# A causal attention and expert layer: another order in the prologue, filler matmuls, maxima in two halves, an earlier load of the last values

## The edit

Five parts. The low halves of row tiles 2 and 3 are made by GpSimd instead of VectorE. In the prologue ScalarE, VectorE and TensorE take their work in another order: the scales of the key weights are turned and spread one fill later, the statistics and the deviations of the second sequence come later, and its tiles 4 to 7 are split and turned one fill later. TensorE runs 34 filler matmuls of the identity into a bank that is not in use yet, around its first turns and spreads. In the attention loop the maximum of a group's weights is taken in two halves, the first one a step earlier, and the two are joined by one more operation; the loads count on a semaphore for each half. The stacked values of the last item are loaded ahead of the first transpose of that item instead of behind it.

```diff
--- before.py
+++ after.py
@@ -126,6 +126,7 @@
         cundo = sb("cundo", [P, COLS], F32)
         abf = sb("abf", [P, NE], BF16)
         amx = sb("amx", [P, 1], F32)
+        half_max = sb("half_max", [P, 2], F32)
         diag = sb("diag", [P, NE], BF16)
         rowmax = sb("rowmax", [P, QT, CT], F32)
         negmax = sb("negmax", [P, QT, CT], F32)
@@ -252,7 +253,7 @@
         first_wv_loaded = [sem(f"first_wv_loaded{i}") for i in range(2)]
         we_loaded = [sem(f"we_loaded{e}") for e in range(NE)]
         be_loaded = sem("be_loaded")
-        group_loaded = sem("group_loaded")
+        group_loaded = [sem(f"group_loaded{i}") for i in range(2)]
         stored = sem("stored")
         consts = sem("consts")
         dve_chain = sem("dve_chain")
@@ -318,8 +319,11 @@
         def tile_at(first, b):
             return {2 * QT * (b - 1) + first + i: b * QT + i for i in range(QT)}
 
-        HI_AT, LOW_AT, TURN_AT, COPY_AT, ROW_AT = ({f: t for b in range(1, B) for f, t in tile_at(first, b).items()}
-                                                  for first in (3, 4, 5, 6, 5))
+        def tiles_at(first, first_1):
+            return {f: t for b in range(1, B) for f, t in tile_at(first_1 if b == 1 else first, b).items()}
+
+        HI_AT, LOW_AT, TURN_AT, COPY_AT, ROW_AT = (tiles_at(*firsts)
+                                                  for firsts in ((3, 4), (4, 5), (5, 6), (6, 6), (5, 6)))
 
         def q_turn(n):
 
@@ -410,11 +414,11 @@
 
             def load_group_q(g, r):
                 sp.dma_start(stage_w.rearrange("p (k c) -> p k c", k=KT)[:, r, :],
-                             wq_v[:, r, g * 512:(g + 1) * 512]).then_inc(group_loaded, 16)
+                             wq_v[:, r, g * 512:(g + 1) * 512]).then_inc(group_loaded[r // 2], 16)
 
             def load_group_o(g, r):
                 sp.dma_start(stage_w.rearrange("p (r n) -> p r n", r=R)[:, r, :],
-                             wo_v[:, g * R + r, :]).then_inc(group_loaded, 16)
+                             wo_v[:, g * R + r, :]).then_inc(group_loaded[r // 2], 16)
 
             def load_k(it):
                 sp.dma_start(kT[it % 2].rearrange("p s c -> p (s c)"),
@@ -481,9 +485,12 @@
                     sp.wait_ge(wq_ready, R * (g + 1))
                     for r in range(2):
                         load_group_o(g, 2 * (at - O_LOAD + 1) + r)
+                if n // QT + 1 == NIT - 1 and n % QT == 3:
+                    sp.wait_ge(o_filled, n - 3)
+                    load_stack(NIT - 1)
                 if is_step(n + 1):
                     transpose_p(n + 1)
-                if n % QT == 3 and n > 3 and n // QT + 1 < NIT:
+                if n % QT == 3 and n > 3 and n // QT + 1 < NIT - 1:
                     sp.wait_ge(o_filled, n - 3)
                     load_stack(n // QT + 1)
             for b in range(B - 1):
@@ -553,7 +560,21 @@
                     w = wv[1][:, i]
                     subtract_scaled(src[:, i, :], w[:, LO, :], w[:, HI, :], KV_COL[m], wkv_ready[1])
 
-            for t in range(NT):
+            def low(t):
+
+                pool.wait_ge(xn_done, t + 1)
+                pool.wait_ge(xhi_done, t + 1)
+                pool.wait_ge(xlo_done, t)
+                pool.tensor_tensor(xs[:, t % 4, LO, :], xn[:, t % 2, :], xs[:, t % 4, HI, :],
+                                   ALU.subtract).then_inc(xlo_done, 1)
+
+            for t in range(3):
+                normalise(t)
+            low(2)
+            normalise(3)
+            low(3)
+            pool.wait_ge(xlo_done, QT)
+            for t in range(QT, NT):
                 normalise(t)
             for m in (2, 3):
                 for i in range(4):
@@ -736,21 +757,25 @@
                 x_high(t)
             copy_xt(0)
             x_high(3)
-            copy_xt(1)
             for i in range(4):
                 kv_piece_hi(0, i)
+            copy_xt(1)
             copy_xt(2)
-            copy_xt(3)
             for f in range(FILLS_KV):
                 kv_high(f)
-                if f in (2, 10, 18):
+                if f == 0:
+                    copy_xt(3)
+                if f in (3, 10, 18):
+                    if f == 3:
+                        kv_piece_hi(1, 2)
+                        kv_piece_hi(1, 3)
                     deviations(f // 8 + 1)
                 if f == 2:
+                    kv_piece_hi(1, 0)
+                    kv_piece_hi(1, 1)
+                if f == 3:
                     act.activation(wg[:, :, HI, :], wg32[:, :, :], ACT.Copy,
                                    scale=cscale[:, WG:WG + 1]).then_inc(wghi_done, 1)
-                if f in (2, 3):
-                    kv_piece_hi(1, 2 * f - 4)
-                    kv_piece_hi(1, 2 * f - 3)
                 if f in HI_AT:
                     x_high(HI_AT[f])
                 if f in COPY_AT:
@@ -1054,11 +1079,8 @@
             spread_mask(FOR_V0)
             low(1)
             spread_reduce(FOR_V0, few)
-            low(2)
             spread_scales(FOR_V0, few).then_inc(a_scaled, 1)
-            kv_piece_lo(0, 0)
-            low(3)
-            for i in range(1, 4):
+            for i in range(4):
                 kv_piece_lo(0, i)
             kv_max(1)
             gate_max()
@@ -1069,13 +1091,13 @@
                     spread_reduce(FOR_K0, few)
                 if f == 1:
                     spread_scales(FOR_K0, few).then_inc(a_scaled, 1)
-                if f in (0, 1, 8, 9, 16, 17):
-                    stats(f // 8 + 1, f % 8)
-                if f in (2, 10, 18):
-                    inverse(f // 8 + 1)
                 if f in (2, 3):
                     kv_piece_lo(1, 2 * f - 4)
                     kv_piece_lo(1, 2 * f - 3)
+                if f in (0, 2, 8, 9, 16, 17):
+                    stats(f // 8 + 1, 1 if f == 2 else f % 8)
+                if f in (3, 10, 18):
+                    inverse(f // 8 + 1)
                 if f in LOW_AT:
                     low(LOW_AT[f])
                 if f == 5:
@@ -1139,9 +1161,13 @@
                                          in1=be[:, bass.ds(e, 1), :].rearrange("p e n -> p (e n)"),
                                          op0=ALU.mult, op1=ALU.add).then_inc(y_out, 1)
 
-            def group_max(g, col, turn):
-                dve.wait_ge(group_loaded, 16 * R * (2 * g + turn + 1))
-                link(dve.tensor_reduce(cmax[:, col:col + 1], stage_w, AX_X, ALU.max, apply_absolute_value=True))
+            def group_max(g, col, turn, half):
+                dve.wait_ge(group_loaded[half], 16 * (R // 2) * (2 * g + turn + 1))
+                ins = dve.tensor_reduce(half_max[:, half:half + 1], stage_w[:, half * 1024:(half + 1) * 1024], AX_X,
+                                        ALU.max, apply_absolute_value=True)
+                if half:
+                    link(ins)
+                    link(dve.tensor_tensor(cmax[:, col:col + 1], half_max[:, 0:1], half_max[:, 1:2], ALU.max))
 
             def group_q_scales(g, bank):
                 link(spread_scales(for_q(g), bank))
@@ -1170,7 +1196,8 @@
             for i in range(NS):
                 expert_out(i)
                 if i == 2:
-                    group_max(0, WQ[0], 0)
+                    group_max(0, WQ[0], 0, 0)
+                    group_max(0, WQ[0], 0, 1)
                 if i == 3:
                     spread_mask(for_q(0))
                 if i == 6:
@@ -1180,7 +1207,8 @@
                 if i in (11, 12, 13, 14):
                     first_q_lo(i - 11)
                 if i == 18:
-                    group_max(0, WO[0], 1)
+                    group_max(0, WO[0], 1, 0)
+                    group_max(0, WO[0], 1, 1)
                 if i == 19:
                     spread_mask(for_o(0))
                 if i == 22:
@@ -1286,11 +1314,15 @@
                     p_low(n + 1)
                 if is_step(n + 2):
                     inverse_sums(n + 2)
+                if at == Q_MAX - 1:
+                    group_max(g, WQ[g], 0, 0)
+                if at == O_MAX - 1:
+                    group_max(g, WO[g], 1, 0)
                 if at == Q_MAX:
-                    group_max(g, WQ[g], 0)
+                    group_max(g, WQ[g], 0, 1)
                     spread_mask(for_q(g))
                 if at == O_MAX:
-                    group_max(g, WO[g], 1)
+                    group_max(g, WO[g], 1, 1)
                     spread_mask(for_o(g))
 
         @block.tensor
@@ -1393,18 +1425,29 @@
                 ins.then_inc(xg_filled, 1)
 
             pe.wait_ge(consts, 8)
+            def keep_busy(n):
+
+                for _ in range(n):
+                    pe.matmul(kvb[KVB - 1][:, :], ident[:, :], ident[:, :].unsqueeze(1).broadcast_to([P, 4, P]),
+                              start=True, stop=True)
+
+            keep_busy(20)
             turn_x(0)
+            keep_busy(4)
             spread_turn(FOR_V0, few)
+            keep_busy(2)
+            spread_all(FOR_V0, few)
             turn_x(1)
-            spread_all(FOR_V0, few)
```

(6 more changed lines are left out.)

## What the kernel has to compute

```python
xn = _layernorm(x)
# attention
q = (xn @ w_q).reshape(B, S, Hkv, g, D); k = (xn @ w_k).reshape(B, S, Hkv, D); v = (xn @ w_v).reshape(B, S, Hkv, D)
scores = jnp.einsum('bqhgd,bkhd->bhgqk', q, k) * scale
scores = jnp.where(causal, scores, -jnp.inf)
attn = jnp.einsum('bhgqk,bkhd->bqhgd', softmax(scores), v).reshape(B, S, Hq * D) @ w_o
# experts
_, top_idx = jax.lax.top_k(xn @ W_gate + b_gate, 2)
y_all = relu(jnp.einsum('bsd,edh->bseh', xn, W_e) + b_e)
ffn = jnp.take_along_axis(y_all, top_idx[..., None], axis=2).mean(axis=2)
out = x + attn + ffn
```

## Where the time went without the edit

| | us |
|---|---|
| median of 3 runs (1371.3 to 1373.3) | 1373.3 |
| the profiled execution, its own time | 1373.35 |
| its span in the trace | 1371.5 |
| TensorE matmuls busy (98%) | 1339.4 |
| VectorE busy (75%) | 1028.5 |
| ScalarE busy (63%) | 861.3 |
| GpSimd busy (25%) | 342.0 |

### Its profile

One profiled execution on the slowest core, in us unless ns is written; L12 is line 12 of the kernel. 1 busy time (PEld: TensorE's weight loads), 2 busy tenths in 40 slices (PEclk: granted clock), 3 DMA queues, 4 the chain that ended last, 5 costly groups with the idle time before them and its releaser, 6 DMA issues.

```text
span 1371.5 us, 23474 instructions
## 1 busy us (share of the span) xinstructions
PE 1339.4 (98%) x7847; PEld 689.1 (50%) x7847; DVE 1028.5 (75%) x3038; ACT 861.3 (63%) x2063; POOL 342.0 (25%) x307
## 2 busy tenths in 40 slices
PE   5999999999999999999999999999999999999998
PEld 2554444554454555555555555455555555555544
DVE  7678743333889878888789897879778787877774
ACT  5562535554776767676766667676767676767663
POOL 2155612331042503151314232232303030303000
PEclk9999999999999999999999999999999999999999
DMA  6895256652667666676767675747565656655657
GB/s 225 274 291 185 95 157 211 203 175 67 139 130 146 138 119 138 126 160 119 149 106 157 125 162 100 153 100 160 107 146 114 116 115 124 129 114 105 115 110 206
DMA packets 428118, 199.22 MB, mean 145 GB/s; under 512 B 369184, under 2 KB 385568, under 8 KB 427872
## 3 DMA queue, kind: packets, MB, share of 16 engines
q1 hardware_dynamic: 422320, 179.11, 56.8%
q0 software_dynamic: 5680, 18.62, 5.1%
HBM read 78.40 MB, written 35.39 MB: 83 GB/s over the span
## 4 chain that ended last, share of the span: by engine, by line
PE 85%; DVE 11%; DMA 1%; ACT 1%; issue 1%; SPq 1%; DVEq 0%
PE gen L1302 29%; PE sco L1302 22%; PE outb L1302 14%; PE att L1515 12%; PE sco L1331 4%; DVE low_half L1247 3%; DVE high_half L1207 2%; PE gen L1331 1%; DVE cmax L1144 1%; DVE acc L1238 1%; PE att L1391 1%; DVE low_half L1225 1%; ACT high_half L807 1%; DVE low_half L1220 1%; DMA yrows<-high_half 1%
## 5 line engine op out<-in xcount | busy, mean ns | idle before, releaser
L807 ACT ACTIVATE high_half<-high_half,negmax,score_scale 128x160 f32<-128x160 f32 (+15 forms) x512 | 307.3, 601 | 193.1 <-DVE negmax L1213 193.0
L1207 DVE CUSTOM_DVE_ANT_0 high_half<-sco,causal 128x160 f32<-128x160 f32 (+15 forms) x512 | 197.7, 437 | 163.0 <-PE sco L1302 162.4
L835 ACT ACTIVATE low_half<-high_half,rinv 128x160 f16<-128x160 f32 (+15 forms) x512 | 224.7, 510 | 97.5 <-DVE rinv L1267 96.5
L1247 DVE SCALAR_TENSOR_TENSOR low_half<-high_half,rinv,low_half 128x32 f16<-128x32 f32 (+12 forms) x608 | 275.5, 516 | 0.0
L1302 PE MATMUL gen<-xt,high_half 128*128 128x512 f16 x1116 | 255.9, 379 | 0.0
L534 POOL TENSOR_SCALAR high_half<-high_half,cscale 128x512 f32<-128x512 f32 x64 | 100.3, 1567 | 554.5 <-ACT high_half L779 282.0
L1302 PE MATMUL gen<-high_half,low_half 128*128 128x512 f16 x1020 | 233.9, 379 | 0.0
L1515 PE MATMUL att<-low_half,high_half 128*128 128x512 f16 (+2 forms) x1344 | 210.2, 304 | 2.7 <-DMA high_half<-vrows 2.7
L1302 PE MATMUL sco<-high_half,low_half 128*128 128x32 f16 (+15 forms) x1536 | 201.8, 279 | 7.3 <-DVE rowmax L1207 7.2
L1515 PEld LDWEIGHTS att<-low_half,high_half 128*128 128x128 f16 x1344 | 126.5, 98 | 106.0 <-issue 4.4
L1302 PEld LDWEIGHTS gen<-xt,high_half 128*128 128x128 f16 x1116 | 108.1, 98 | 118.8
(11 more groups left out here) (155 smaller groups left out, 1415.8 us busy)
## 6 DMA issues: line engine op xcount, KB each, us to landing
yrows<-high_half SPq DMA_DIRECT2D x39, 256.0 KB, 2.8
vrows<-high_half SPq DMA_DIRECT2D x32, 256.0 KB, 3.3
krows<-high_half SPq DMA_DIRECT2D x32, 256.0 KB, 2.2
high_half<-in_L_attn_w_q_dram SPq DMA_DIRECT2D x32, 256.0 KB, 3.4
high_half<-krows SPq DMA_DIRECT2D x32, 256.0 KB, 3.1
high_half<-vrows SPq DMA_DIRECT2D x32, 256.0 KB, 3.4
high_half<-in_L_attn_w_o_dram SPq DMA_DIRECT2D x32, 256.0 KB, 3.5
low_half<-in_L_ffn_W_e_dram SPq DMA_DIRECT2D x6, 1024.0 KB, 8.0
```

The source lines that it names most:

```text
L807: last = act.activation(row, row, ACT.Exp, bias=negmax[:, i, c:c + 1], scale=score_scale[:, (it // B) % 2:(it // B) % 2 + 1], accum_out=ro ...
L835: last = act.activation(ps_split[i][:, HI, c, 0:w], pr[i][:, at:at + w], ACT.Copy, scale=rinv[:, i, c:c + 1])
L1207: ins = dve.tensor_tensor_reduce(pr[i][:, a:a + w], sco[score_bank(f)][:, at:at + w], causal[:, S - w:S], 1.0, LOWEST, ALU.add, ALU.max, r ...
L1247: return dve.scalar_tensor_tensor(out=dst, in0=pr[i][:, at + src:at + src + n], scalar=rinv[:, i, c:c + 1], in1=p[:, HI, c, src:src + n], ...
```

## On the chip

Run time stayed within half a per cent, down by 0.23%.

The changed kernel takes 1370.4 us (median of 22 runs, 1367.4 to 1373.8) against 1373.2 us before (22 runs): a ratio of 0.9977, with a 95% interval of 0.9970 to 0.9983, or about 3.2 us (0.0023 x 1373.2); the two medians differ by 2.7 us. The forecast was 8 us. The profiled execution of the changed kernel took 1367.4 us, the shortest of its 22 runs, and its span is 6.0 us shorter than the one before; so the pair of traces shows nearly twice what the runs show, and both have to be explained.

A forecast was written before the change was run, and what follows sets the result against it. TensorE, busy 98% of the span, was taken to bound the kernel. Prologue 3.2, group maxima 3.5 and tail 2.0 sum to 8.7 us, taken as 8 for interplay: 1365.3 us expected, between 1361.0 and 1370.5.

The forecast's parts named there:

- The prologue was to save 3.2 us: Prologue: fillers and two low halves moved to GpSimd end the first fill earlier; key matmuls start near 28.3 us, not 31.50.
- the shift reaches the end: After the prologue: TensorE has hardly a wait after the key matmuls' earlier start, so the 3.2 us saved carry through.
- The maxima in two halves were to save 3.5 of 6.8 us of waits: Attention loop: halving takes about 0.9 us off the late step at each of seven TensorE waits; 6 at most, 3.5 counted.
- one stretch with 1.18 us of idle time: Attention loop, at 550.78: VectorE's idle time in the step before, given as an example of where halving the maximum pays.
- The earlier load of the last stacked values was to save 2 us: Tail: issuing the last item's stacked values ahead of the transpose removes TensorE's wait of 2.69 us; 2 us counted.
- only 0.7 us would be given back: Tail: the next transpose still takes 5.02 us to issue and may give back 0.7 us of the removed wait.

## Afterwards

### Why the forecast had the direction and not the size

The change made the kernel 3.2 us faster (ratio 0.9977, 0.9970 to 0.9983); 8 us were forecast. The measured 1370.4 us lies just inside the stated range of 1361.0 to 1370.5 us, but its terms didn't come out as forecast. **The main cause of the gain is the prologue: with it alone the kernel measured 0.9981 (0.9972 to 0.9990), about 2.6 us, which is most of what the whole change gives.** Its filler matmuls are needed for that: with them left out and all else kept, the kernel measured 0.9999 (0.9987 to 1.0012). The other two parts, from which 5.5 us were expected, add some 0.5 us together by these ratios, which the intervals don't tell from nothing. The steps that failed are the sizes of these two parts, the halved maxima first of all.

- *The prologue was to save 3.2 us, with key matmuls at 28.3 us.* Right up to that point: they start at 28.53 us instead of 31.50 us. Both the fillers and the order carry it in the traces: without the filler matmuls the first twelve matmuls take 4.84 us, and the key matmuls start at 30.05 us. The small step that failed is "the shift reaches the end". Row tile 7 was put one fill later, its low half fell behind the next sequence's statistics on VectorE, and TensorE loses 0.6 us waiting for it; 2.36 us arrive at the third expert tile, 0.84 us without the fillers. From there the shift held in the traces.
- *The maxima in two halves were to save 3.5 of 6.8 us of waits.* This is the term that was mis-sized most. In five traces with halves the attention loop, from the bias of the fifth step to that of the 119th, takes 924.6 to 924.7 us, and in two with whole maxima behind the same prologue 925.0 us: 0.3 to 0.4 us are won. A half costs 1.18 us and the join 0.16 us, and where VectorE has no idle time between the earlier and the later step, two halves and the join only take 0.27 us more than one whole maximum, and TensorE waits that much longer. The forecast had taken one stretch with 1.18 us of idle time as typical for more than half of the places. There the wait of 0.87 us did go, as did one other of seven; one shrank, from 1.09 to 0.21 us, and four grew, as from 0.92 to 1.18 us. In the runs, whole maxima put back alone measured 0.9990 (0.9981 to 0.9999), 1.8 us more than the change, but the trace of it lost about 1.7 us to a fall of the clock in the expert stage, and with the prologue alone, whole maxima too, the kernel measured 0.9981. Whether the runs owe the halves more than the 0.3 us stays open.
- *The earlier load of the last stacked values was to save 2 us.* The wait of 2.69 us for them went, and three waits for transposes, 2.47 us together, came. SyncE issues these loads (3.17 us) and the transposes (four in 13.20 us) in one queue without a pause, so the loads, put ahead, hold the transposes up. The step that failed is that only 0.7 us would be given back. From the bias of step 119 to the last addition, five traces with the new order take 89.5 to 90.5 us, and two with the old order and no fall of the clock there 89.95 and 90.42 us, so no gain is shown. With the load put back alone the kernel measured 0.9984 (0.9975 to 0.9993), about 1 us more than the change, in an interval that also holds the change's own ratio.
- *Not in the forecast: the clock and a wait that varies.* The pair of traces differs by 6.0 us, 2.8 us more than the runs. Two rows account for most of it. The trace before has a stretch at a granted clock of 0.50 behind its wait in the tail (twelve matmuls in 3.60 us instead of 1.96 us: 1.6 us), which is as much as the tail's 1.62 us. The expert stage was 1.28 us shorter in the trace after. VectorE waits there for a store to land: the result of the tile behind the third follows it after 5.6 us in the trace after and in that of the prologue alone, and after 6.6 to 6.9 us in the other six, the kernel before among them. What is left, 2.36 us of the prologue and 0.71 us of the loop, adds up to 3.1 us, near the 3.2 us of the runs, in which falls of the clock come and go.
- *A loss that can come in any run.* TensorE stands idle in the expert stage for up to 1.8 us and then 0.7 us, before and after the change. In three of the five traces of variants without fillers there the granted clock fell right behind that; it then cost about 1.7 us. With ten filler matmuls added there, the change measured 0.9961 (0.9946 to 0.9975), 1368.7 us with a spread of 0.4 us over five runs. The changed kernel alone had a granted clock of 1.000 in 7 of 22 runs, mean 1368.4 us; the other 15 average 1371.0 us. The kernel before had 1.000 in 29 of its 50 runs beside the experiments, but there the column says less about the time: in the larger group of these, 22 runs at 1.000 and nine at 0.999 both average 1372.4 us. So fewer runs of the changed kernel show a full clock; why is open.

The Trainium skill, "TensorE: Matmul & The Clock Gate", Part 1, says of TensorE's clock that "the default state is throttled, and activity releases the throttle", and that one kernel's number of slow matmuls differs from run to run. The traces agree with the first by the matmuls' times, as the clock column reads 1.00 in both prologues: the twelve matmuls of the first fill took 4.84 us without fillers and 2.96 us (0.81 + 2.15) with them. Of the second, the runs show that the same code had a mean granted clock between 0.997 and 1.000.

Four things stay open: why fewer runs of the changed kernel show a full clock; whether the new order of the tail gains anything, and whether the halves gain more than the traces show, since both are smaller than the intervals; and what the fillers would give with the old order of the prologue, which was not run.

### What to carry to other kernels

Before work is moved to an earlier step, read the engine's idle time in both steps at every place where it would move, not at one: where there is none, the move only adds its overhead. When a wait names one transfer, look at what stands behind that transfer in the same issue queue; putting it first can hold up the next. A single trace against a single trace showed nearly twice the runs' gain here, so compare the granted clock and the stage times with a second trace before a term is believed.

### What the runs showed of the hardware

- Short idle times of TensorE, in a kernel that keeps it 98% busy, were followed by half clock: 1.21 us and 0.75 us with one small matmul between them, then a mean clock of 0.62 over the next 4 us; and one wait of 2.69 us, then 0.50. With ten fillers in the first place the one trace there has 1.00, and its five runs lie within 0.4 us.
- A fall isn't certain after the same idle time: the trace before has 1.82 us and 0.65 us in the expert stage and no fall, one of the variants has 1.80 us and 0.74 us and a fall.
- The clock column can read 1.00 while matmuls go at roughly half rate: in the first fill before, one weight load came every 0.43 us under a column of 1.00, as against some 0.23 us a matmul in the next fill.
